# Two chained cross-attention layers: own instruction orders for both ends, and a row bias by transposed sums

### Which function is being tuned?

```python
# layer 0
q = x @ Wq + bq;  k = ctx @ Wk + bk;  v = ctx @ Wv + bv
w = softmax((q @ k.T) / 16, axis=queries)
h = w @ v + x
y = (h - mean(h)) * rsqrt(var(h) + 1e-6) * gamma + beta
# layer 1, with weights of its own
Q = y @ Wq1 + bq1;  K = ctx @ Wk1 + bk1;  V = ctx @ Wv1 + bv1
out = y + softmax(Q @ K.T / 16, axis=context) @ V @ Wo + bo
```

### What was edited?

- Row bias: the six split matmuls of `project_bias0` go. GpSimd multiplies x with u0 spread over all rows (`weigh_u0`, into `xr`), VectorE sums along the rows (`sum_z0`, 128x4), and TensorE transposes each of the four columns, broadcast to 128x128, so that the row bias lies along the free axis on every partition.
- The low parts of the first batch's layer-0 weights are made by VectorE (`p0_low_first`) and not by GpSimd.
- The layer-1 preparation is cut into steps (`turn_w1`, `make_w1`, `copy_w1`, `prepare_w1`) that stand in the head's lists among the steps of batches 0 to 2.
- Each engine has three lists: a head for batches 0 and 1 and the start of 2, a steady one walked four times, and a tail for the last two batches. The steady lists are also in another order than before.
- Waits on the shared PSUM bank are worked out by who used it last; the order of the loads on the queue is the same.

```diff
-        def run(body, pre, eng):
-            pre[0]()
-            body(None, None, batch(0, 0), AHEAD)
-            pre[1]()
-            body(batch(0, 0), None, batch(0, 1))
-            for pair in range(PAIRS):
-                body(batch(pair, 1), batch(pair, 0), batch(pair, 2))
-                body(batch(pair, 2), batch(pair, 1), batch(pair, 3))
-            body(batch(PAIRS, 1), batch(PAIRS, 0), None)
-            body(None, batch(PAIRS, 1), None)
+STEADY = range(2, 6)
+        ROLE = {"a": 0, "b": -1, "c": 1}
+        def steps_of(order):
+            head, steady, tail = order
+            yield from head
+            for n in STEADY:
+                for name, who, i in steady:
+                    yield name, n + ROLE[who], i
+            yield from tail
+TENSOR_HEAD = (
+    ("project_q0", 0, 0), ("project_bias0", 0, 0), ("scores0", 0, 0), ("scores0", 0, 1), ("turn_w1", 0, 0),
+    ("turn_ctx", 0, 1), ("scores0", 0, 2), ("scores0", 0, 3), ("scores0", 0, 4), ("turn_ctx", 0, 2),
+    ("scores0", 0, 5), ("weigh0", 0, 0), ("scores0", 0, 6), ("turn_w1", 0, 1), ("turn_w1", 0, 2), ("scores0", 0, 7),
+    ("weigh0", 0, 1), ("turn_x", 1, 0), ("make_w1", 0, 0), ("weigh0", 0, 2), ("scores0", 0, 8), ("make_w1", 0, 1),
+    ("weigh0", 0, 3), ("scores0", 0, 9), ("turn_x", 1, 1), ("make_w1", 0, 2), ("weigh0", 0, 4), ("weigh0", 0, 5),
...
+GPSIMD_HEAD = (
+    ("weigh_u0", 0, 0), ("ctx_low", 0, 0), ("weigh_u0", 1, 0), ("sum_weights", 0, 1), ("sum_weights", 0, 2),
+    ("ctx_low", 0, 1), ("sum_weights", 0, 3), ("sum_weights", 0, 4), ("sum_weights", 0, 5), ("sum_weights", 0, 6),
...
             def project_bias0(a, _):
-                for c in range(EC):
-                    mm = split3(ps_misc[:], u0_hi[:, c, :], u0_lo[:, c, :], xT_hi[:, c, :], xT_lo[:, c, :],
-                                start=(c == 0), stop=(c == EC - 1))
+                pe.wait_ge(z0_done, a + 1)
+                misc_free("project_bias0", a)
+                for t in range(TB):
+                    mm = nc.tensor.transpose(ps_misc[:, t * P:(t + 1) * P], z0[:, t:t + 1].broadcast_to([P, P]), ident[:])
                 mm.then_inc(cb_ps, 1)
...
+            def weigh_u0(a, _):
+                pool.wait_ge(x_loaded[a % 2], 16 * (a // 2 + 1))
+                if a == 0:
+                    pool.wait_ge(u0_done, 1)
+                elif a == 1:
+                    pool.wait_ge(z0_done, a)
+                else:
+                    pool.wait_ge(c1_part_done, a - 1)
+                nc.gpsimd.tensor_tensor(xr[:], x_sb[a % 2][:], u0_row[:].unsqueeze(1).broadcast_to([P, TB, E]), ALU.mult
+                                        ).then_inc(xu0_done, 1)
...
+            def sum_z0(a, _):
+                dve.wait_ge(xu0_done, a + 1)
+                if a > 0:
+                    dve.wait_ge(cb_ps, a)
+                nc.vector.tensor_reduce(z0[:], xr[:], AX_X, ALU.add).then_inc(z0_done, 1)
...
+            def p0_low_first(a, i):
+                dve.wait_ge(p0_hi_done, i + 1)
+                if (held := split_before(a, i)) is not None:
+                    dve.wait_ge(pv0_ps, held)
+                m, h = rows(i), (MT * a + i) % RH
+                nc.vector.tensor_tensor(p0_lo[0:m, h, :], p0[0:m, ring0(i), :], p0_hi[0:m, h, :].bitcast(F32), ALU.subtract
+                                        ).then_inc(p0_lo_first, 1)
...
             def weigh0(a, i):
...
+                if a == 0:
+                    pe.wait_ge(p0_lo_first, i + 1)
+                else:
+                    pe.wait_ge(p0_lo_done, MT * (a - 1) + i + 1)
...
+            def make_w1(_, i):
+                if i == 0:
+                    pe.wait_ge(wT_copied, 4)
+                    make_a(1, s1_bank(2))
+                    pe.wait_ge(reps_done, 2 * EC)
...
+                elif i == 1:
+                    pe.wait_ge(reps_done, 3 * EC)
...
```

More of the change, by code:

```diff
@@ L1 @@
-from collections import namedtuple
 from contextlib import ExitStack
@@ L76 @@
-GPSIMD_ORDER = (
[7 rows of a table removed]
-)
-WARM = (10, 2, 4)
[L88 to L97, removed]
[15 rows of a table added]
+)
+TENSOR_TAIL = (
[34 rows of a table added]
+    ("project_out", 7, 0), ("project_out", 7, 1),
+)
+TENSOR_ORDER = (TENSOR_HEAD, TENSOR_STEADY, TENSOR_TAIL)
+SCALAR_HEAD = (
[29 rows of a table added]
+)
+SCALAR_STEADY = (
[16 rows of a table added]
+)
+SCALAR_TAIL = (
[27 rows of a table added]
+)
+SCALAR_ORDER = (SCALAR_HEAD, SCALAR_STEADY, SCALAR_TAIL)
+VECTOR_HEAD = (
[26 rows of a table added]
+    ("normalised", 1, 0), ("normalised", 1, 1), ("finish", 0, 0), ("finish", 0, 1), ("max0", 2, 5),
+    ("bias_row1", 1, 0), ("recip0", 2, 4), ("q1_low", 1, 0), ("recip0", 2, 5),
+)
@@ L112, in xattn_kernel @@
     RH = 3
-    SPLIT = tuple(range(MT))
     def ring0(i):
@@ L121, in before0 @@
         back, last = (1, i) if i == MT - 1 else ((0, i - R0) if i >= R0 else (1, i + MT - 1 - R0))
[L122 to L130, removed]
+        return None if back and a == 0 else (back, last)
     def split_before(a, i):
[L134 to L137, removed]
+        return MT * a + i - RH + 1 if MT * a + i >= RH else None
     def summed(n, i):
         return (MT - 1) * n + max(i, 1)
-    PAIRS = (B - 2) // 2
     assert L == P and T == BANK and EC == 2 and TB == 4 and B % 2 == 0
@@ L206, in xattn_kernel @@
         a1_gamma = sb("a1_gamma", [P, EC, P])
-        u0_hi, u0_lo = (sb(f"u0_{part}", [P, EC, P], F32R) for part in ("hi", "lo"))
+        u0_row = sb("u0_row", [P, E])
+        z0 = sb("z0", [P, TB])
         wv0_hi, wv0_lo = (sb(f"wv0_{part}", [P, E], F32R) for part in ("hi", "lo"))
@@ L275, in s1_banks @@
         def s1_banks(b, t):
-            return (ps_l0 if last(b) and t % 2 else ps_s1)[:].rearrange("p (k m) -> p k m", m=BANK)
+            return (ps_l0 if b == B - 1 and t % 2 else ps_s1)[:].rearrange("p (k m) -> p k m", m=BANK)
         ps_turn = [s1_bank(k) for k in range(3)]
@@ L332, in xattn_kernel @@
             sem("ctx_lo_done"), sem("wsum_done"), sem("y_part_done"), sem("y_res_done"))
-        apart_regs = {eng: eng.alloc_register("apart") for eng in (nc.vector, nc.gpsimd)}
         def wait_apart(eng, semaphore, value):
-            if not isinstance(value, int):
-                apart_reg = apart_regs[eng]
-                eng.reg_mov(apart_reg, value)
-                value = eng.snap(apart_reg, min_val=1)
             eng.wait_ge(ident_done, 1)
@@ L395, in pre0 @@
                 sp.dma_start(wk_sb[0], wk0).then_inc(w_loaded[0], 16)
-                load_x(batch(0, 0))
+                load_x(0)
                 for g in range(GROUPS):
-                    load_ctx(batch(0, 0), g)
+                    load_ctx(0, g)
                 sp.dma_start(wq_sb[1], wq1.rearrange("(c p) h -> p c h", p=P)).then_inc(w_loaded[1], 16)
@@ L411, in pre0, with store @@
                     sp.dma_start(row, v.rearrange("(o e) -> o e", o=1).broadcast_to([P, E])).then_inc(landed, 16)
-            def pre1():
-                pass
-            def body(a, b, c, done=()):
-                if a and c and a.n == 0:
-                    load_next_x(batch(0, 2))
-                if b and c:
-                    for g in range(GROUPS):
-                        load_ctx(c, g, after=True)
-                    if not last(c):
-                        load_next_x(batch(c.n // 2, c.n % 2 + 1))
-                if b is None:
-                    return
-                dst = out[bass.ds(b.n, 1)].rearrange("o (t p) e -> p (o t) e", p=P)
+            def store(b):
+                dst = out[bass.ds(b, 1)].rearrange("o (t p) e -> p (o t) e", p=P)
                 for h in range(2):
-                    sp.wait_ge(o_done, 2 * b.n + h + 1)
+                    sp.wait_ge(o_done, 2 * b + h + 1)
                     sp.dma_start(dst[:, 2 * h:2 * h + 2, :], y_res[:, 2 * h:2 * h + 2, :]
                                  ).then_inc(out_free[h], 16)
-            run(body, (pre0, pre1), sp)
+            pre0()
+            for c in range(2, B + 3):
+                if c < B:
+                    for g in range(GROUPS):
+                        load_ctx(c, g)
+                    load_x(c)
+                if c >= 3:
+                    store(c - 3)
             for h in range(2):
@@ L475, in scores0 @@
                 if i % TB == 0:
-                    pe.wait_ge(ctxT_lo_done, GROUPS * a.n + i // TB + 1)
+                    pe.wait_ge(ctxT_lo_done, GROUPS * a + i // TB + 1)
                 if i == 0:
-                    pe.wait_ge(qw0_lo_done, a.n + 1)
-                if i >= 2 or not first(a):
-                    pe.wait_ge(s0_read, MT * a.n + i - 1)
+                    pe.wait_ge(qw0_lo_done, a + 1)
+                if i >= 2 or a > 0:
+                    pe.wait_ge(s0_read, MT * a + i - 1)
@@ L481, in scores0 @@
                 m = slice(i * P, i * P + rows(i))
-                split3(ps_s0[0:rows(i), (a.par + i) % 2, :], ctxT_hi[a.par][:, m], ctxT_lo[a.par][:, m],
```

(278 more changed lines are left out.)

404 lines of the change are left out of this document (186 added, 218 removed), and 269 rows, old and new, of tables (GPSIMD_ORDER, GPSIMD_STEADY, GPSIMD_TAIL, SCALAR_HEAD).

### What does the profiler show before the change?

How to read it: one execution, slowest core, us unless ns; L and a number is a source line. 1 busy time by engine, 2 the same in 40 slices (tenths; PEclk the granted TensorE clock), 3 DMA queues, 4 the chain that set the end, 5 groups by cost and what they waited for, 6 DMA issues and landing times.

```text
span 506.4 us, 7869 instructions
## 1 busy us (share of the span) xinstructions
PE 463.0 (91%) x2426; PEld 381.4 (75%) x2426; DVE 363.6 (72%) x872; ACT 385.1 (76%) x798; POOL 361.7 (71%) x327
## 2 busy tenths in 40 slices
PE   8759977899999999999999999999999998798786
PEld 8447655788878888788778887888878876685675
DVE  2365476768886797769877898679776987577844
ACT  3575957799789968997889968996889877862452
POOL 0294968788598858896798859885889679963400
PEclk9989978999999999999999999999999999999989
DMA  8500030000130013001210013001300010001001
GB/s 242 117 0 1 1 107 0 1 1 1 57 92 1 2 43 107 1 1 43 69 39 1 1 43 107 1 1 43 107 1 1 2 41 1 1 1 42 1 0 41
DMA packets 23895, 17.28 MB, mean 34 GB/s; under 512 B 1055, under 2 KB 23854, under 8 KB 23854
## 3 DMA queue, kind: packets, MB, share of 16 engines
q1 hardware_dynamic: 23850, 16.79, 11.2%
q10 hardware_dynamic: 4, 0.00, 0.0%
HBM read 12.59 MB, written 4.19 MB: 33 GB/s over the span
## 4 chain that ended last, share of the span: by engine, by line
PE 75%; DVE 10%; ACT 7%; issue 5%; POOL 2%; DVEq 0%; POOLq 0%; ACTq 0%
PE ps_s L441 10%; PE ps_s L556 9%; PE ps_s L443 9%; PE ps_s L442 9%; PE ps_l L441 8%; PE ps_l L442 8%; PE ps_l L443 8%; DVE max L959 4%; ACT p L789 3%; PE ps_s L530 3%; PE ps_s L572 3%; DVE c_part L946 2%; PE ps_l L449 2%; POOL wsum L1070 1%; PE ps_l L506 1%
## 5 line engine op out<-in xcount | busy, mean ns | idle before, releaser
L1077 POOL TENSOR_TENSOR p_lo<-p,p_hi 128x512 fp32r<-128x512 f32 (+1 forms) x104 | 133.6, 1290 | 63.3 <-ACT p_hi L760 63.3
L1070 POOL TENSOR_TENSOR wsum<-wsum,p 128x512 f32<-128x512 f32 (+1 forms) x88 | 113.7, 1292 | 5.8 <-ACT p L752 2.7
L894 DVE TENSOR_TENSOR p1T_lo<-ps_s,p1T_hi 128x512 fp32r<-128x512 f32 (+1 forms) x104 | 68.6, 683 | 31.6 <-ACT p1T_hi L797 31.5
L797 ACT CAST p1T_hi<-ps_s 128x512 fp32r<-128x512 f32 (+1 forms) x104 | 59.1, 585 | 30.6 <-PE ps_s L556 18.0
L746 ACT ACTIVATE p<-s_sb,min 128x512 f32<-128x512 f32 (+1 forms) x104 | 75.2, 725 | 3.3 <-issue 1.5
L752 ACT ACTIVATE p<-p,r 128x512 f32<-128x512 f32 (+1 forms) x104 | 73.1, 720 | 5.8 <-DVE r L889 5.7
L882 DVE CUSTOM_DVE_ANT_0 s_sb<-ps_l,cb 128x512 f32<-128x512 f32 (+1 forms) x104 | 69.8, 682 | 9.9 <-PE ps_l L443 5.7
L959 DVE TENSOR_REDUCE max<-ps_s 128x1 f32<-128x804 f32 x60 | 59.1, 993 | 16.2 <-PE ps_s L443 13.6
L789 ACT ACTIVATE p<-ps_s,bias 128x1206 f32<-128x1206 f32 (+1 forms) x60 | 55.6, 929 | 18.5 <-DVE bias L970 18.1
L760 ACT CAST p_hi<-p 128x512 fp32r<-128x512 f32 (+1 forms) x104 | 63.4, 618 | 1.3 <-PE ps_l L443 0.7
L556 PE MATMUL ps_s<-ident,p 128*128 128x128 f32 (+1 forms) x416 | 58.6, 279 | 5.0 <-ACT p L789 5.0
(11 more groups left out here) (164 smaller groups left out, 1055.9 us busy)
## 6 DMA issues: line engine op xcount, KB each, us to landing
ctx_sb<-in_ctx_dram SPq DMA_DIRECT2D x24, 256.0 KB, 3.8
x_sb<-in_x_dram SPq DMA_DIRECT2D x8, 512.0 KB, 3.6
out_dram<-y_res SPq DMA_DIRECT2D x16, 256.0 KB, 2.2
p<-in_L_xattn_Wq_dram SPq DMA_DIRECT2D x2, 256.0 KB, 3.7
ctx_sb<-in_ctx_dram SPq DMA_DIRECT2D x8, 32.5 KB
p<-in_L_xattn_Wk_dram SPq DMA_DIRECT2D x2, 128.0 KB, 3.8
p<-in_L_xattn_Wv_dram SPq DMA_DIRECT2D x2, 128.0 KB, 4.3
p<-in_L_xattn_Wo_dram SPq DMA_DIRECT2D x1, 256.0 KB, 4.6
```

The costliest lines, as they stand in the source:

```text
L894: nc.vector.tensor_tensor(p1T_lo[0:m, i % RING, :], ps_turn[i % 3][0:m, :], p1T_hi[0:m, i % RING, :].bitcast(F32), ALU.subtract).then_inc( ...
L1070: nc.gpsimd.tensor_tensor(total, total, p0[0:m, ring0(i), :], ALU.add).then_inc(wsum_done, 1)
L1077: nc.gpsimd.tensor_tensor(p0_lo[0:m, h, :], p0[0:m, ring0(i), :], p0_hi[0:m, h, :].bitcast(F32), ALU.subtract).then_inc(p0_lo_done, 1)
```

### How long did it take before?

| | before |
|---|---|
| median of 3 | 506.4 us |
| the profiled execution: own time / span | 508.15 us / 506.4 us |
| granted TensorE clock, mean | 0.98 |
| TensorE busy | 463.0 us, 91% |
| VectorE busy | 363.6 us, 72% |
| ScalarE busy | 385.1 us, 76% |
| GpSimd busy | 361.7 us, 71% |
| chain that ended last | TensorE 75%, VectorE 10%, ScalarE 7%, issue 5%, GpSimd 2% |

### What was expected?

The prediction took TensorE to set the pace in the middle of the run but not at its two ends. From 506.4 us it took 7.5 (row bias), 11 (head) and 3 (tail), giving 484.9; it predicted 485 us, between 474 and 497.

### Did it help?

New time over old: 0.9469, so faster.

The changed kernel takes 479.33 us (median of 4, 478.87 to 480.85); the kernel before takes 506.38 us. The ratio is 0.9469, 95% interval 0.9446 to 0.9491: 27.0 us less. The profiled execution has a span of 477.1 us (506.4 before), so the two traces differ by 29.3 us.

A forecast was written before the change was run, and what follows sets the result against it.

The forecast's parts named there:

- Row bias: Each batch: four transposes replace six matmuls, 0.94 us less for TensorE, 7.5 us over eight; GpSimd product and VectorE sum fit in.
- Head: First batch: layer-1 preparation spread between tiles, thirteen low parts off GpSimd; 11 us of some 20 come back.
- The clock: At 30 to 40 and 70 to 90 us: missing clock costs 7.2 us more, beside 8.6 us of idle time.
- Tail: Last batch stays a serial chain of layer 1; 3 us back from the GpSimd-bound stretch around 440 us.
- The rival: Steady order: late low parts, TensorE waits 4 us in each of eight batches, clock falls; about 515 us; slower 0.07.

### Why the direction and the row bias were right, and the head was worth more than forecast

The forecast was 485 us (474 to 497) from 506.4; measured are 479.3 us. The row bias was right and the head had the right places, but the total came as near as it did because a head taken too low stood against a row bias and a tail taken somewhat too high.

**Main cause.** The head: the first batch no longer waits for one engine at a time. With the first batch's low parts back on GpSimd the kernel took 493.13 us (ratio to the kernel before 0.970), with the layer-1 preparation back in one block 489.86 us (0.9628), and with both 498.57 us (0.9801), against 0.9469 for the whole change: the two are worth 16.8 us of the 27. In the traces layer 1 of the first batch starts at 85.7 us before, at 66.0 us after the change, and at 83.0 us with both put back. Replacing the row bias's six matmuls is worth 6.2 us (0.9591 with them put back), and the orders alone the rest, about 4 to 6 us (0.989 with low parts, block and six matmuls all put back).

**Row bias, right.** The forecast took 0.94 us per batch by the steps of the chain, not by the mean durations of about 0.39 us for a matmul, which overlap and would have given about 1.9 us. The steady period is 54.1 us after the change and 55.0 us with the six matmuls put back alone, so 0.9 us; before the change it was 55.1. The GpSimd product (2.4 us) and the VectorE sum fitted in: TensorE is still busy for 59.15 of 60 us in the middle. The eight batches were forecast at 7.5 us; the whole part measures 6.2.

**Head, mis-sized.** This is the step that failed. The forecast estimated that 11 us of some 20 lost to idle time and low clock come back; 16.8 us hang on the two parts. It looked in the right places but took about half of the losses without a reason for the share. Between 20 and 90 us TensorE idled 15.7 us and the missing clock was worth 8.5 us before the change; after it these are 5.8 us and nothing, and with both parts put back they are 14.4 and 8.6 us again. So nearly all that went had two causes. The first was GpSimd, with 2 x 1.29 us per tile of the first batch against ScalarE's 2.1 us (exponential 0.73, normalising 0.72, high part 0.62; reading out a sum adds up to 0.2). The second was the preparation block, in which TensorE worked at a granted clock of 0.57 (34.5 to 41 us) and ScalarE was busy for 0.7 of those 6.5 us. After the change ScalarE is busy for 29.9 of the 30 us from 20 to 50 us, and from 30 to 40 us TensorE is too.

**The clock, right as a cost but not as a sum of its own.** The forecast counted 7.2 us of missing clock beside the idle time. With GpSimd slow again, the granted clock fell to between 0.70 and 0.84 from 40 to 60 us, behind stretches in which TensorE waited for GpSimd. Three small extra matmuls per gap brought it back to 1.00: the first batch ended at 59.8 us instead of 60.4, so there the low clock cost next to nothing, but the dependent chain from its row sums to layer 1 took 14.7 us instead of 18.9, and the kernel 489.57 us (0.9641) instead of 493.13 (0.970). Of these 4.2 us about 1.4 are matmuls at the low clock; 1.9 are two VectorE operations that took 1.35 us each beside GpSimd's and 0.41 us with the extra matmuls. The clearer place was the block: its weight matmuls took 6.75 us in it and 3.48 us spread out. By the Trainium skill, "TensorE: Matmul & The Clock Gate", section "What's actually happening", the array's default state is the throttled one and activity releases it; the trace agrees, with steps of 0.43 us for 0.23 behind the waits for GpSimd.

**Tail, too high and in another place.** The forecast took 3 us back from the GpSimd-bound stretch ahead of the last batch's row sums, and left the chain of layer 1 behind them as it was. In that stretch little changed: the last two row sums lie 52.2 us apart, 53.3 before, and 0.9 us of this is the row bias. GpSimd is still full there (19.4 of 20 us at 390 to 410 us, 19.3 before), since its low parts of the last batch did not move. The gain came behind it: from the last batch's row sums to the end it was 55.0 us before and 53.3 after, 1.7 us less.

**The rival did not come.** The strongest way to a slower kernel was late low parts in the steady order. In the trace TensorE's idle time in the middle is as small as before (0.85 and 0.88 of 60 us). Its price was also low by its own terms: eight waits of 4 us on 484.9 us make 516.9 us before any clock, not 515.

**What stays open.** How the orders' share divides between the second batch and the tail is read from traces, not measured by a run that puts back one list alone; and its interval is wide (0.7 to 1.5%). The gain in the second batch, about 2 us in the trace with all three parts put back, has no term in the forecast. The tail varies by itself: with the low parts back on GpSimd and the same tail, the last two row sums lie 53.8 us apart instead of 52.2, at a granted clock of 0.97 instead of 1.00 there.

### What carries over to other kernels?

In a pipeline whose steady state is bound by one engine, look at the head and the tail as kernels of their own: list what each engine needs per tile there, and move work off the engine with the highest number, even if in the steady state that engine has room. Set-up work that several engines hand to each other belongs between the tiles of the first batch, where each hand-over hides behind other work. Price a removed matmul by the step from one to the next in the chain, and a low clock by the matmuls of TensorE's own chain that fall into it, not by the stretch in which it is low.

### What did the runs show of the hardware that was not expected?

VectorE and GpSimd hinder each other in the new head. GpSimd's running sum, 20 to 66 us and then 90 to 380 us of the changed kernel (duration min/median/max in ns):

```profile
L1299 POOL TENSOR_TENSOR wsum<-wsum,p x12: 1285/1392/1818, 24.4 to 61.2; 128x512 f32<-128x512 f32 x11, 65x512 f32<-65x512 f32 x1
```

```profile
L1299 POOL TENSOR_TENSOR wsum<-wsum,p x58: 1275/1294/1322, 94.0 to 368.2; 128x512 f32<-128x512 f32 x52, 65x512 f32<-65x512 f32 x6
```

and VectorE's low parts in the head, with a scaling of two elements a partition beside them:

```profile
L1112 DVE TENSOR_TENSOR p_lo<-p,p_hi x13: 672/686/1232, 22.0 to 51.2; 128x512 fp32r<-128x512 f32 x12, 65x512 fp32r<-65x512 f32 x1
```

```profile
L1266 DVE TENSOR_SCALAR scaled<-small x1: 1252/1252/1252, 43.5 to 43.5; 128x2 f32<-128x2 f32 x1
```

Where VectorE makes low parts from two operands in SBUF, the sums stretch by up to 0.5 us (all five above 1.5 us overlap such a low part), and some VectorE operations take as long as one of GpSimd's. The Trainium skill, "SBUF — State Buffer", section "Who interferes with whom", says that a VectorE instruction with two SBUF inputs contends with a GpSimd instruction that reads SBUF, under an exclusive lock. The trace agrees: in the steady stretch, where VectorE's low parts have one operand in PSUM, the same sums never take more than 1.32 us. The price stays small in the changed kernel; with the low parts back on GpSimd, two of VectorE's normalising operations took 1.35 us beside it instead of 0.41, in the chain of waits. All the same VectorE is the better place: a low part is 0.69 us on VectorE in the median and 1.29 us on GpSimd.
